# Beta added to x by DMA, batches in their own order, and first-head loads and edge turns moved ahead of the stage boundary

**Trace summary.** One profiled execution on the slowest core, in us unless ns is written; L12 is line 12 of the kernel. 1 busy time (PEld: TensorE's weight loads), 2 busy tenths in 40 slices (PEclk: granted clock), 3 DMA queues, 4 the chain that ended last, 5 costly groups with the idle time before them and its releaser, 6 DMA issues. The chain is left out here.

```text
span 1648.8 us, 43766 instructions
## 1 busy us (share of the span) xinstructions
PE 1353.1 (82%) x17840; PEld 1195.2 (72%) x17840; DVE 1502.2 (91%) x2548; ACT 1292.9 (78%) x1201; POOL 164.5 (10%) x118
## 2 busy tenths in 40 slices
PE   5988898239988998889799979887989799889980
PEld 3544455139887888888798879886988788888880
DVE  4888899658998999899989998998999899999994
ACT  3878788389987888788878978886988698888800
POOL 0455455400000000000000000000000000000000
PEclk9999999669999999899999989998999899999995
DMA  6999885981495669565956595668567765834101
GB/s 144 243 291 274 282 282 186 318 263 53 85 161 140 149 139 158 143 148 129 181 147 174 119 173 131 180 107 152 130 180 129 130 162 149 155 120 148 46 2 52
DMA packets 215627, 261.99 MB, mean 159 GB/s; under 512 B 147144, under 2 KB 147536, under 8 KB 204880
## 3 DMA queue, kind: packets, MB, share of 16 engines
q1 hardware_dynamic: 212880, 225.62, 44.9%
q0 software_dynamic: 2560, 33.56, 19.6%
HBM read 253.12 MB, written 106.70 MB: 218 GB/s over the span
## 5 line engine op out<-in xcount | busy, mean ns | idle before, releaser
L1014 PE MATMUL m_ps<-uv,mask 128*128 128x130 f16 x8192 | 1026.2, 226 | 87.5 <-DVE other L1056 86.1
L1016 PE MATMUL m_ps<-uv,other 128*128 128x130 f16 x8192 | 1025.7, 227 | 2.2 <-issue 2.2
L939 ACT ACTIVATE bits<-s_row,neg_now 128x2048 int8<-128x2048 f32 x504 | 973.4, 1995 | 7.9 <-DMA s_row<-score_cols 4.4
L1014 PEld LDWEIGHTS m_ps<-uv,mask 128*128 128x128 fp8e4 x8192 | 830.2, 102 | 120.5 <-issue 120.5
L1016 PEld LDWEIGHTS m_ps<-uv,other 128*128 128x128 fp8e4 x8192 | 824.7, 101 | 1.7 <-issue 1.7
L1050 DVE TENSOR_TENSOR mask<-bits,at 128x1024 int32<-128x1024 int32 x256 | 310.8, 1215 | 15.0 <-PE m_ps L1016 9.3
L1056 DVE TENSOR_TENSOR other<-mask,at 128x1024 int32<-128x1024 int32 x256 | 311.0, 1216 | 0.0
L534 PE MATMUL h_ps<-wx,normed_t 128*128 128x296 f32 x512 | 150.2, 439 | 31.5 <-DVE score L626 31.5
L1008 PE MATMUL m_ps<-lone,eps_row 1*128 1x260 f16 x512 | 80.9, 278 | 115.0 <-DMA lone<-h_sum 50.6
L1073 DVE SCALAR_TENSOR_TENSOR parts<-m_ps,rho_now,v_part 128x130 f32<-128x130 f32 x512 | 144.2, 343 | 33.0 <-ACT v_part L948 33.0
L367 POOL TENSOR_TENSOR tables<-whole,tables 128x1040 f16<-128x1040 f32 x64 | 144.6, 2261 | 145.6 <-ACT tables L492 145.6
(11 more groups left out here) (82 smaller groups left out, 840.9 us busy)
## 6 DMA issues: line engine op xcount, KB each, us to landing
uv_rows<-tables SPq DMA_DIRECT2D x32, 1040.0 KB, 8.6
uv<-uv_rows SPq DMA_DIRECT2D x32, 1040.0 KB
edge_pairs<-adj_dram POOLq DMA_DIRECT2D x32, 1024.0 KB, 13.7
s_row<-score_cols SPq DMA_DIRECT2D x32, 1024.0 KB, 7.3
h_rows<-haug SPq DMA_DIRECT2D x8, 2080.0 KB
h_own<-h_rows SPq DMA_DIRECT2D x8, 2080.0 KB, 18.2
xt<-x_dram SPq DMA_DIRECT2D x8, 2048.0 KB, 9.9
y<-x_dram SPq DMA_DIRECT2D x8, 2048.0 KB, 19.1
```

Source lines behind the costliest of these rows:

```text
L939: one = nc.scalar.activation(of_node(bits[q][:].bitcast(I8), j), s_row[q][:], ACT.Sign, scale=-1.0, bias=neg_now[q][:, j:j + 1])
L1014: nc.tensor.matmul(sums[:, it, 0:COLS], tile_of(mask[u % 2], j, it), uv[q][:, j, 0:COLS], start=False, stop=False)
L1016: last = nc.tensor.matmul(sums[:, it, COLS:2 * COLS], tile_of(other[u % 2], j, it), uv[q][:, j, COLS:2 * COLS], start=False, stop=j == til ...
```

**Old kernel.**

| what | value |
|---|---|
| time, median of 3 runs | 1654.58 us (1653.26 to 1656.38) |
| profiled execution: own time / span | 1650.53 us / 1648.8 us |
| VectorE (DVE) busy | 1502.2 us, 91% |
| TensorE (PE) busy | 1353.1 us, 82% |
| ScalarE (ACT) busy | 1292.9 us, 78% |
| mean granted TensorE clock, share of full | 0.924 |
| DMA, mean over the span | 159 GB/s, 261.99 MB |

**Task.**

```python
h = relu(layernorm(x))                          # per node, over 256 features
h = einsum('bnd,hde->bhne', h, W)               # 4 heads of 64
e_src, e_dst = h . a_src, h . a_dst             # one number per node, head and type
weight = leaky_relu(e_src_i + e_dst_j, 0.01) where adj[i, j], else -1e9
attention = softmax(weight, axis=-1)
out = relu(attention @ h + bias) + h
out = (out - mean) / sqrt(var + eps) * ln_gamma + ln_beta    # over the 64 features of a head
x = x + out
```

**Patch.** The beta that was added to `y` by a VectorE operation for each head is now added to x in DRAM. For batches 1 to 7 a DMA copies the batch's x to a scratch tensor, and a DMA with an adding write on GpSimd's queue adds beta to it; `y` is loaded from there. Batch 0 gets beta by one VectorE operation over the whole of `y`.

The first stage now goes through the batches in their own order. During its last batch the sync engine loads the first head's scores and tables into tiles that outlive the stage. Two of the first four edge turns are issued in the next-to-last batch and two in the last. The waits for the first stage's stores move into the second stage, and the first comparisons are divided 6 to ScalarE and 10 to VectorE where they were 8 and 8. The core of the diff:

```diff
@@ -133,7 +136,20 @@
 
+        s_row0 = sb(keep, "s_row0", [P, nodes], F32)
+        uv0 = sb(keep, "uv0", [P, tiles, 4 * AUG], F16)
+        lone = [sb(keep, f"lone{i}", [1, 2, 2, AUG], F16) for i in (0, 1)]
+        neg_now = [sb(keep, f"neg_now{i}", [P, tiles], F32) for i in (0, 1)]
+        rho_now = sb(keep, "rho_now", [P, tiles, HEADS], F32)
+        s_loaded = [sem(keep, f"s_loaded{i}") for i in (0, 1)]
+        uv_loaded = [sem(keep, f"uv_loaded{i}") for i in (0, 1)]
+        rows_stored = [sem(keep, f"rows_stored{q}") for q in (0, 1)]
+        uv_stored = [sem(keep, f"uv_stored{g}") for g in range(groups)]
+        sum_stored = sem(keep, "sum_stored")
+
         turned = (edge_dram, at, at_loaded, edge_cast)
+        ahead = (s_row0, uv0, lone, neg_now, rho_now, s_loaded, uv_loaded)
+        stored = (rows_stored, uv_stored, sum_stored)
         with ExitStack() as early:
...
@@ -179,8 +195,7 @@
 
-                last_batch = x_rows[x_rows.shape[0] - tiles * P:, :]
-                sp.dma_start(tile_pairs(xt[0][:]), in_pairs(last_batch)).then_inc(x_loaded[0], 16)
+                sp.dma_start(tile_pairs(xt[0][:]), in_pairs(x_rows[0:tiles * P, :])).then_inc(x_loaded[0], 16)
                 sp.wait_ge(a_clear, 1)
...
@@ -191,7 +206,7 @@
                     sp.dma_start(to[:, :], flat.to_broadcast([P, DIM])).then_inc(broadcast, 16)
-                next_batch = x_rows[x_rows.shape[0] - 2 * tiles * P:x_rows.shape[0] - tiles * P, :]
+                next_batch = x_rows[tiles * P:2 * tiles * P, :]
                 sp.dma_start(tile_pairs(xt[1][:]), in_pairs(next_batch)).then_inc(x_loaded[1], 16)
...
@@ -318,7 +332,7 @@
         def at(b):
-            return batches - 1 - b
+            return b
 
...
@@ -361,6 +375,9 @@
                 last.then_inc(ones_made, 1)
+                for i in (0, 1):
+                    last = nc.gpsimd.memset(lone[i][:], 0.0)
+                last.then_inc(sums_clear, 1)
 
...
@@ -405,6 +422,19 @@
 
+                def load_first():
+
+                    sp.wait_ge(rows_stored[0], 16 * (START + STORES * (steps - 1)))
+                    sp.dma_start(s_row0[:], scoreT_dram[SRC:SRC + 1, 0:span].to_broadcast([P, span])
+                                 ).then_inc(s_loaded[0], 16)
+                    for g in range(groups):
+                        sp.wait_ge(uv_stored[g], 16 * (START + batches - 2))
+                    sp.dma_start(uv0[:].rearrange("p t c -> p (t c)"), uv_dram[0:P, :]).then_inc(uv_loaded[0], 16)
+                    sp.wait_ge(sums_clear, 1)
+                    sp.wait_ge(sum_stored, 16 * (START + batches - 2))
+                    sums = hsum_dram[0:1, :].rearrange("o (l h e) -> o h l e", l=2, h=HEADS)
+                    sp.dma_start(lone[0][:, 1, :, :], sums[:, 0, :, :]).then_inc(uv_loaded[0], 16)
+
                 def store_sum(b):
...
@@ -416,8 +446,10 @@
                         load(b + 1, 1 - q)
-                    if is_at(b, batches):
-                        for k in range(groups):
+                    if is_at(b, batches - 1):
+                        load_first()
+                    for k in range(groups):
+                        if is_at(b, batches - 2 + k // 2):
                             sp.wait_ge(edge_cast[k % 2], 16 * (k // 2 + 1))
...
@@ -429,11 +461,6 @@
                 all_batches(sp, slots)
-                for q in (0, 1):
-                    sp.wait_ge(rows_stored[q], 16 * (START + STORES * steps))
-                for g in range(groups):
-                    sp.wait_ge(uv_stored[g], 16 * (START + batches))
-                sp.wait_ge(sum_stored, 16 * (START + batches))
 
...
@@ -734,6 +761,17 @@
 
+def by_partition(rows):
+
+    return rows.rearrange("(p t) c -> p (t c)", p=P)
+
+
+def add_betas(nc, xb_dram, betas_dram, beta_added, b, span):
+
+    nc.gpsimd.dma_start(by_partition(xb_dram[b * span:(b + 1) * span, :]), by_partition(betas_dram),
+                        accum_op=ALU.add, max_dma_last_dim=8192).then_inc(beta_added, 16)
+
+
 def cast_unit(nc, pool, adj_rows, edge_dram, edge_cast, k, parity):
...
@@ -769,16 +807,17 @@
     COLS = 2 * AUG
+    FIRST_BITS = 6
     edge_dram, at, at_loaded, edge_cast = turned
+    s_row0, uv0, lone, neg_now, rho_now, s_loaded, uv_loaded = ahead
+    rows_stored, uv_stored, sum_stored = stored
     with ExitStack() as s:
-        bits = [sb(s, f"bits{i}", [P, tiles // 2, 2 * span], U8) for i in (0, 1)]
+        bits0 = sb(s, "bits0", [P, tiles // 2, 2 * span], U8)
         mask = [sb(s, f"mask{i}", [P, tiles // 2, 2 * UNIT], U8) for i in (0, 1)]
         other = [sb(s, f"other{i}", [P, tiles // 2, 2 * UNIT], U8) for i in (0, 1)]
-        uv = [sb(s, f"uv{i}", [P, tiles, 2 * COLS], F16) for i in (0, 1)]
-        lone = [sb(s, f"lone{i}", [1, 2, 2, AUG], F16) for i in (0, 1)]
-        s_row = [sb(s, f"s_row{i}", [P, span], F32) for i in (0, 1)]
-        neg_now = [sb(s, f"neg_now{i}", [P, tiles], F32) for i in (0, 1)]
-        rho_now = sb(s, "rho_now", [P, tiles, HEADS], F32)
+        bits = [bits0, sb(s, "bits1", [P, tiles // 2, 2 * span], U8)]
+        uv = [uv0, sb(s, "uv1", [P, tiles, 2 * COLS], F16)]
+        s_row = [s_row0, sb(s, "s_row1", [P, span], F32)]
         h_own = sb(s, "h_own", [P, tiles, HEADS * AUG], F32)
...
@@ -834,19 +873,21 @@
                             v_copied, evacuated, folded, rden_done, weighted, biased, h_used, summed, centred,
-                            squared, var_done, dev_done, rstd_done, scale_done, gamma_done, y_added, y_done):
+                            squared, var_done, dev_done, rstd_done, scale_done, gamma_done, y_done):
                     pool.sem_inc(one, START)
-                for one in (*uv_loaded, *s_loaded, h_loaded, x_loaded, y_stored):
+                for one in (*uv_loaded, *s_loaded, h_loaded, x_loaded, y_stored, x_copied):
                     pool.sem_inc(one, 16 * START)
-                for i in (0, 1):
-                    last = nc.gpsimd.memset(lone[i][:], 0.0)
-                last.then_inc(sums_clear, 1)
-
-                for n in range(units - CASTS_AHEAD):
+                for n in range(units - HEADS):
                     if n > 0:
                         pool.wait_ge(centred, done(n - 1))
-                    cast_unit(nc, pool, adj_rows, edge_dram, edge_cast, n + CASTS_AHEAD,
-                              (n + CASTS_AHEAD) % 2)
+                    if n < units - CASTS_AHEAD:
+                        cast_unit(nc, pool, adj_rows, edge_dram, edge_cast, n + CASTS_AHEAD,
+                                  (n + CASTS_AHEAD) % 2)
+                    if n == 2:
+                        pool.wait_ge(betas_filled, 16)
+                    if n % HEADS == 2:
+                        pool.wait_ge(x_copied, 16 * done(n // HEADS))
+                        add_betas(nc, xb_dram, betas_dram, beta_added, n // HEADS + 1, span)
 
...
@@ -866,8 +907,14 @@
 
+                def copy_x(b):
+                    rows = bass.ds(b * span, span)
+                    sp.dma_start(by_partition(xb_dram[rows, :]), by_partition(x_rows[rows, :])
+                                 ).then_inc(x_copied, 16)
+
                 def load_x(b):
-                    sp.dma_start(tile_pairs(y[:]), batch_rows(x_rows, b)).then_inc(x_loaded, 16)
+                    wait_apart(sp, beta_added, 16 * b, passed)
+                    sp.dma_start(tile_pairs(y[:]), batch_rows(xb_dram, b)).then_inc(x_loaded, 16)
 
...
@@ -892,6 +939,11 @@
                         load_x(b)
+                    if h == 1 and is_first(b):
+                        flat = beta.rearrange("h e -> (h e)").rearrange("(o n) -> o n", o=1)
+                        sp.dma_start(betas_dram[:, :], flat.to_broadcast([span, DIM])).then_inc(betas_filled, 16)
+                    if h == 1 and not last:
+                        copy_x(b + 1)
                     if h == HEADS - 1 and not last:
...
@@ -903,12 +955,14 @@
 
-                load_scores(0, 0, 0)
-                sp.wait_ge(sums_clear, 1)
-                load_uv(0, 0, 0)
+                for q in (0, 1):
+                    sp.wait_ge(rows_stored[q], 16 * (START + STORES * (batches // 2)))
+                for one in (*uv_stored, sum_stored):
+                    sp.wait_ge(one, 16 * (START + batches))
+                sp.sem_inc(rows_out, 1)
                 load_scores(0, 1, 1)
                 load_h(0)
-                load_x(0)
+                sp.dma_start(tile_pairs(y[:]), batch_rows(x_rows, 0)).then_inc(x_loaded, 16)
                 for h in range(HEADS):
...
@@ -940,6 +994,8 @@
                         one.then_inc(bits_done, 1)
+                    elif isinstance(n, int) and n == 0 and j == FIRST_BITS - 1:
+                        one.then_inc(first_compared, 1)
 
...
@@ -979,11 +1035,12 @@
                 take_neg(0, 0, 0)
-                for j in range(half_tiles):
+                for j in range(FIRST_BITS):
                     compare(0, 0, j)
-                act.wait_ge(bits_done, done(chunks // 2 - 1))
```

(61 more changed lines are left out.)

**Effect.** The edit saved 1.2% of the run time.

| | kernel before | changed kernel |
|---|---|---|
| time, median of 4 runs | 1653.92 us (1653.12 to 1656.38) | 1632.72 us (1629.27 to 1640.45) |
| ratio to the kernel before | 1 | 0.9876, 95% interval 0.9839 to 0.9913 |
| profiled execution: own time / span | 1650.53 / 1648.8 us | 1633.21 / 1631.4 us |
| VectorE busy | 1502.2 us, 91% | 1471.5 us, 90% |
| DMA moved, mean | 261.99 MB, 159 GB/s | 293.45 MB, 180 GB/s |

The changed kernel is 21.2 us faster (1653.92 less 1632.72); 46 us had been forecast, and 1632.72 us lies above the forecast's upper bound of 1628 us. Its runs also lie further apart: 11 us between the lowest and the highest, against 3 us.

What follows compares the result with a forecast made beforehand. The prediction took VectorE to set the second stage's pace (929.65 of 960 us busy), with ScalarE next at the stage boundary. It summed 36 + 14 - 1 - 3 = 46 us, giving 1608 us, between 1592 and 1628 us.

Steps and rivals of the forecast that it cites:

- VectorE's work: Second stage: taking the addition of beta, 1.13 us each, out of all 32 pairs of batch and head saves 36 us.
- the one addition for batch 0: First pairs of batch 0: about 4.5 us of VectorE work where ScalarE is the full engine; charged at 1 us.
- TensorE's margin: Second stage, 600 to 1560 us: TensorE busy 838.74 of 960 us; VectorE savings count nearly one for one until it is used up.
- The stage boundary: Between the stages: early scores and tables let ScalarE restart near 339 us, not 353 us; 14 us gained, not VectorE's 22.
- The step that failed: Last two batches of the first stage, and the added copies: 3 us charged for shared DMA.
- the way to a slower kernel: Each batch's edge turns or x held up 8 us or more by the adding write: 56 us back, near 1664 us; slower 0.06.

Runs made afterwards that it cites:

- the four runs behind the 1614.4 us: Changed kernel with the tensor of betas filled from the SBUF copy of beta, adding write left in place: 1614.36 us (1601.99 to 1617.2).

**Why the prediction was right in its mechanism and wrong in its sum.**

**Main cause.** The DMAs that were to relieve VectorE took about 29 us of its gain back, by their form and their place and not by their amount: the changed kernel takes 1632.7 us, the same kernel without any DMA for beta, which leaves beta out of batches 1 to 7, 1603.7 us, and the kernel with all of that traffic, but with the tensor of betas filled from SBUF and the adding write issued one pair earlier, 1601.8 us. So the whole change could have brought 51 us; it brought 21. The measured time lies above the forecast's range of 1592 to 1628 us.

**VectorE's work, forecast 36 us less 1: right within 2 us.** The forecast counted 32 additions of 1.13 us in an engine that had been busy 97% of the stage, less 1 us for the one addition for batch 0. With the stage boundary changed alone the kernel took 1636.7 us, and with the additions gone as well, and no DMA in their place, 1603.7 us: 33 us. TensorE's margin, which the forecast had named as the limit, was enough.

**The stage boundary, forecast 14 us: right, a little small.** The forecast took the shift of ScalarE, which needs the second head's scores, and not the 20 us by which the first mask came earlier. The first two comparable points of the traces are 13.4 us apart, and the boundary changed alone brought 16.5 us, with its early loads and turns in it. The two gains together came to 49.5 us where 49 had been forecast; that they agree so closely is in part luck, since the one was 2 us short and the other 2.5 us over.

**The step that failed: 3 us "for the turns and early loads that now share the last two batches' DMA, and for the added copies".** No row was given for this charge, and it measured 29 us. The plain copies of x, which it named, cost nothing (1603.9 us with them alone). Two other DMAs cost the rest:

- The fill of the tensor of betas, which the forecast did not look at, reads one row of 1 KB of DRAM 2048 times. Alone it made the kernel 10.7 us slower (1614.4 against 1603.7 us). For 24 us, from 381.3 to 405.5 us of the changed kernel, no packet of instructions came through while the fill and the copy behind it held the DMA engines full at 67 GB/s; TensorE stood for 12.5 us with no engine to wait for, and ran again 2 us after the next packet. With the fill alone the silence was 24.0 us and the stop 12.65 us. That TensorE's own instructions were missing is an inference: the records do not say whose instructions a packet holds. The Trainium skill ("Runtime: NRT & Kernel Launch", Instruction fetch mechanics) says that an engine's sequencer fetches its instructions in blocks of 16 KiB by a DMA queue of its own; the trace agrees, with 157 packets and 2.57 MB in that queue, 16 KB each. The Trainium skill calls the cost of crossing such a block mostly hidden; here, if the inference holds, it was not.
- The adding write was issued so late that it was still running for 11 us after the batch's edge turns had begun. It held up the first turn of every batch (17.1 to 18.9 us to landing, against 11.0 to 11.7 us with the adding write earlier). At most boundaries nothing was lost by that. At some, one in one profile and two in another, later turns and the next cast took up to 42 and 39 us to land, and the batch lost 22 us in the one and 11 and 6 us in the other. At the worst one the instruction queue was silent for 27.2 us and TensorE stood for 28.9 us, which looks like the stop beside the fill. Issued one pair earlier, with the same bytes, the adding write cost nothing: 1601.8 us against 1614.4 us, and runs within 1.5 us of each other instead of 15. Of the four runs behind the 1614.4 us, with the write still late, one took 1602.0 us: the loss does not come in every run.

The adding write's part is 12.5 us by this pair of kernels. It is 18.3 us between the kernel with the fill alone and the changed kernel (1614.4 and 1632.7 us), and that with the 10.7 us of the fill makes the 29. The difference is within what the second part varies from run to run. The forecast had named an adding write that holds up the turns as the way to a slower kernel, but as eight microseconds in every batch; in the traces it was a collision at one or two of the seven boundaries, and it took back a part of the gain and not all of it.

**What stays open.** The runs show that the adding write's place decides, and that it holds up the first turn at every boundary, good or bad. They do not show why turns and a cast, once they run late together, move only 31 GB/s between them, nor why the same overlap is harmless at other boundaries.

**What to carry to other kernels.**

Work that is moved from a full engine to DMA is not priced by its bytes alone: look at what else is in flight in the same microseconds, above all what every engine depends on, its own instructions among it. Put a new transfer where the DMA rows of the profile show a gap, and well ahead of the transfers that the next stage waits for; here one pair earlier was worth 12.5 us between the medians. A tensor of repeated rows is written from a copy that is already spread over the partitions, and not by rereading one row of DRAM.

**What the runs showed of the hardware that was not expected.**

- Writing 2 MB to DRAM by rereading one 1 KB row took 35.8 us in the changed kernel and 36.8 us alone, at 67 GB/s with all DMA engines busy; from 128 partitions of SBUF the same 2 MB took 14.6 us.
- TensorE can stop with no engine to wait for: 12.65 us in the middle of a pass while the fill held the DMA engines, and 28.9 us before the first matmul of a pass at a batch boundary (6.9 us at most in the kernel before). The view of waits calls this "issue". In both places the instruction queue had no packet for 24.0 to 27.2 us, where its silences in the second stage of the kernel before were at most 16.3 us; its row in the DMA view is where to look next.
- Transfers of different queues slow each other: beside an adding write of GpSimd's queue SyncE's first edge turn of a batch took 17.1 to 18.9 us to land, and 11.0 to 11.7 us where the adding write had ended before. The Trainium skill ("DMA: Bandwidth & Descriptors", Issuing engines are not separate DMA queues) says that transfers issued by different engines run on the same 16 DMA engines and interleave; these landings agree.
- An adding write of 2 MB from DRAM to DRAM took a median of 25.2 us to land in its late place, beside the edge turns, and 19.6 us one pair earlier; a plain copy of the same size took a median of 18.5 us.
